# Linear layers and perceptrons of a graph network in groups of four tiles, with two buffers each

## The chip, the cores and the metric

The kernel runs on one core of a Trainium2 chip. The metric is the device time of one execution in microseconds (us). Three runs of the kernel before gave a median of 7633.78 us (7623.94 to 7659.19).

## What is computed

Four graph layers work on the same 6250 nodes with 64 features and the same 200000 edges. Each layer first normalizes the node features, applies a relu and adds its result to `x`:

- layer 0: two GATv2 convolutions (`x @ Wl.T + bl` and `x @ Wr.T + br`, then a score, a softmax and a sum over the edges of each node), the second with a skip layer `x @ Wskip.T + bskip`;
- layer 1: GIN, the sum over neighbours, then a perceptron `maximum(h @ W1 + b1, 0) @ W2 + b2` and a batch norm;
- layer 2: attention along the edges with `qk` and `v` from linear layers, then an output layer `out @ o_w.T + o_b`;
- layer 3: two GCN convolutions, of which the first has 128 hidden features, so that its weight and the second's form one more perceptron.

All of it is float32 at the interface.

## The kernel before

The node features lie in SBUF as 49 tiles (`NT`) of 128 nodes (`P`), each 128x64. A dense layer needs each tile transposed first, since TensorE contracts over partitions. TensorE (PE) does this by a multiplication with the identity, the result lands in PSUM, an engine copies it to SBUF (`ht`, whose 65th row of ones carries the bias), PE multiplies it with the weight, and an engine copies the product out.

`linear` (L178 to L224) does this in 7 rounds of 7 tiles (`TB`), each engine in a hardware loop (`Fori`). In a round VectorE (DVE) copies the seven tiles to `stage` (L199), PE transposes them (L212), ScalarE (ACT) copies them to `ht` (L224), PE multiplies them (L216) and DVE copies the product out (L201). `stage`, `ht` and the PSUM tiles exist once, so a round ends before the next one's first transpose. A float32 matmul shows up as two MATMUL records and two weight loads. `linear` is called five times: for the two GATv2 convolutions and for `qkv` with 128 output columns, for the skip layer and the attention's output with 64.

`mlp` (L1076 to L1138) has the same rounds with two products: after the copy to `ht` by ACT (L1136), PE makes the first product in two pieces of 512 and 384 columns (L1125), ACT applies the relu (L1138), PE makes the second (L1129), and DVE copies it out (L1109). It is called twice, in GIN and in GCN.

Each of these is a phase. A phase's engines end at a common barrier, and GpSimd (POOL) then clears the phase's semaphores one by one; the next phase starts behind a second barrier. So the phases never overlap.

The two long phases are the edge passes of the GATv2 convolutions (`gat_edges`), one for each convolution, from the same source function. Their engines run hardware loops of 8 edge groups a turn. DVE's loop (L769) has 49 turns in each pass, every turn with eight unrolled groups: masks for the edges (L736, L737), the running maximum (L757 to L765) and, woven in, the counting of the adjacency (L699, L700) with a small inner loop per group. A short second loop (L771) follows. gat1's `linear` stands ahead of the first pass, gat2's `linear` between the two passes, and the other five touched stages behind the second.

The instructions of an engine lie in memory, and the engine's sequencer fetches them by DMA. The trace names the queues of these fetches "instruction": q8 carries packets of PE, q14 those of the other engines.

Of the kernel before, what the change touches and what calls it, by code (L numbers as in the profile page):

```python
# [12 lines left out]
F32 = mybir.dt.float32  # L13
# [4 lines left out]
ACT = mybir.ActivationFunctionType  # L18
AX = mybir.AxisListType

P = 128
N = 6250
D = 64
E = 200000
NT = -(-N // P)
# [4 lines left out]
EP = NG * GE  # L30
NGC = -(-NG // P)
NGP = NGC * P
TB = 7
RING = 8
DRAIN = 5
HB = 2 * NT
# [137 lines left out]
            act.activation(sd[:, 0:NT], var[:, 0:NT], ACT.Sqrt).then_inc(s_sd, 1)  # L174


@phase
def linear(nc, k, tag, h, w_d, width, out, ident):  # L178

    s_w, s_one = k.sem(tag + "_w"), k.sem(tag + "_one")  # L180
    s_stage, s_tr, s_ht, s_mm = (k.sem(tag + x) for x in ("_staged", "_turned", "_ht", "_mm"))
    s_out = k.sem(tag + "_out")
    with ExitStack() as own:
        w_sb = k.sb(tag + "_w_sb", [D + 1, width], F32, own)
        stage = k.sb(tag + "_stage", [P, TB, D], F32, own)
        ht = k.sb(tag + "_ht_sb", [D + 1, TB * P], F32, own)
        turned = k.ps(tag + "_tp", [P, 1024], F32, own)
        made = k.ps(tag + "_mp", [P, 1024], F32, own)
        block = own.enter_context(nc.Block())

        @block.sync
        def _(sp):
            sp.dma_start(w_sb[:], w_d).then_inc(s_w, 16)

        @block.vector
        def _(dve):
            dve.memset(ht[D:D + 1, :], 1.0).then_inc(s_one, 1)
            with dve.Fori(0, NT // TB) as i:
                dve.tensor_copy(stage[:], h[:, bass.ds(i * TB, TB), :]).then_inc(s_stage, 1)  # L199
                dve.wait_ge(s_mm, i + 1)  # L200
                dve.tensor_copy(out[:, bass.ds(i * TB, TB), 0:width],  # L201
                                made[:, 0:TB * P].rearrange("p (t f) -> p t f", f=P)[:, :, 0:width]).then_inc(s_out, 1)

        @block.tensor
        def _(pe):
            pe.wait_ge(s_w, 16)
            pe.wait_ge(s_one, 1)
            with pe.Fori(0, NT // TB) as i:
                pe.wait_ge(s_stage, i + 1)
                pe.nop(nofuse=True)  # L210
                for j in range(TB):
                    last = pe.transpose(turned[0:D, j * P:(j + 1) * P], stage[:, j, :], ident[:])  # L212
                last.then_inc(s_tr, 1)
                pe.wait_ge(s_ht, i + 1)
                for j in range(TB):
                    last = pe.matmul(made[:, j * P:j * P + width], ht[:, j * P:(j + 1) * P], w_sb[:],  # L216
                                     start=True, stop=True)
                last.then_inc(s_mm, 1)

        @block.scalar  # L220
        def _(act):
            with act.Fori(0, NT // TB) as i:
                act.wait_ge(s_tr, i + 1)
                act.activation(ht[0:D, :], turned[0:D, 0:TB * P], ACT.Copy).then_inc(s_ht, 1)  # L224


@phase
# [847 lines left out]
@phase  # L1075
def mlp(nc, k, tag, h, wa_d, hid, wb_d, bias_row, out, ident):  # L1076

    s_w, s_one, s_stage, s_tr, s_ht, s_m1, s_h2, s_mm = (k.sem(tag + x) for x in (
        "_w", "_one", "_staged", "_turned", "_ht", "_first", "_hidden", "_mm"))
    kb = hid + bias_row  # L1080
    nodes = TB * P
    cut = [(0, 512), (512, nodes)]
    with ExitStack() as own:
        wa = k.sb(tag + "_wa", [D + 1, hid], F32, own)
        wb = k.sb(tag + "_wb", [kb, D], F32, own)
        stage = k.sb(tag + "_stage", [P, TB, D], F32, own)
        ht = k.sb(tag + "_ht_sb", [D + 1, nodes], F32, own)
        h2 = k.sb(tag + "_h2_sb", [kb, nodes], F32, own)
        turned = k.ps(tag + "_tp", [P, 1024], F32, own)
        hidden = k.ps(tag + "_hp", [P, 1024], F32, own)  # L1090
        made = k.ps(tag + "_mp", [P, 512], F32, own)
        block = own.enter_context(nc.Block())

        @block.sync
        def _(sp):
            sp.dma_start(wa[:], wa_d).then_inc(s_w, 16)
            sp.dma_start(wb[:], wb_d).then_inc(s_w, 16)

        @block.vector
        def _(dve):  # L1100
            dve.memset(ht[D:D + 1, :], 1.0)
            if bias_row:
                dve.memset(h2[hid:hid + 1, :], 1.0)
            dve.drain().then_inc(s_one, 1)
            with dve.Fori(0, NT // TB) as i:
                dve.tensor_copy(stage[:], h[:, bass.ds(i * TB, TB), :]).then_inc(s_stage, 1)
                dve.wait_ge(s_mm, i + 1)
                dve.nop(nofuse=True)
                dve.tensor_copy(out[:, bass.ds(i * TB, TB), 0:D],  # L1109
                                made[:, 0:TB * D].rearrange("p (t f) -> p t f", f=D))  # L1110
                dve.drain()

        @block.tensor
        def _(pe):
            pe.wait_ge(s_w, 32)
            pe.wait_ge(s_one, 1)
            with pe.Fori(0, NT // TB) as i:
                pe.wait_ge(s_stage, i + 1)
                pe.nop(nofuse=True)
                for j in range(TB):  # L1120
                    last = pe.transpose(turned[0:D, j * P:(j + 1) * P], stage[:, j, :], ident[:])
                last.then_inc(s_tr, 1)
                pe.wait_ge(s_ht, i + 1)
                for a, b in cut:
                    last = pe.matmul(hidden[0:hid, a:b], wa[:], ht[:, a:b], start=True, stop=True)  # L1125
                last.then_inc(s_m1, 1)
                pe.wait_ge(s_h2, i + 1)
                for j in range(TB):
                    last = pe.matmul(made[:, j * D:(j + 1) * D], h2[:, j * P:(j + 1) * P], wb[:], start=True, stop=True)  # L1129
                last.then_inc(s_mm, 1)  # L1130

        @block.scalar
        def _(act):
            with act.Fori(0, NT // TB) as i:
                act.wait_ge(s_tr, i + 1)
                act.activation(ht[0:D, :], turned[0:D, 0:nodes], ACT.Copy).then_inc(s_ht, 1)  # L1136
                act.wait_ge(s_m1, i + 1)
                act.activation(h2[0:hid, :], hidden[0:hid, 0:nodes], ACT.Relu).then_inc(s_h2, 1)  # L1138


@phase
# [302 lines left out]
def build(nc, ins, out_d, stage):  # L1444
    ctx = ExitStack()
    with ctx:
# [29 lines left out]
        with ExitStack() as lay:  # L1476
            plan = Counting(k, lay)
            adjacency_plan(nc, k, ins["dst_row"], ins["src_c"], ins["dst_c"], mm_d, wt_d, plan)
            g = node("g_sb", lay)
            for n in (1, 2):  # L1480
                tag = f"gat{n}"
                with ExitStack() as edges:
                    with ExitStack() as own:
                        xlr = node(tag + "_xlr", own, 2 * D)
                        linear(nc, k, tag + "_lin", h if n == 1 else g, ins[f"wlr{n}"], 2 * D, xlr, ident)
                        gat_tables(nc, k, tag + "_tab", xlr, rows_d, xr_d)
                    acc = k.sb(tag + "_acc", [P, HB, D + 1], F32, edges)
                    top = k.sb(tag + "_top", [P, HB], F32, edges)
                    gat_edges(nc, k, tag, ins["ea"], ins["src_g"], dst16_d.rearrange("(g e) -> g e", e=GE), code_d,
                              rows_d, xr_d, ins[f"we{n}"], ins[f"att{n}"], acc, top, ident, iota_node, turns, plan, adj_d, n - 1)  # L1490
                    gat_merge(nc, k, tag, acc, top)
                    if n == 1:
                        gat_mean(nc, k, acc, g, vec["bo1"], stats)
                    else:
                        with ExitStack() as own:
                            skip = node("skip", own)
                            linear(nc, k, "skip", h, ins["wskip"], D, skip, ident)
                            gat_mean(nc, k, acc, g, vec["bo2"], stats, skip)
                if n == 1:
                    if stage == "gat1":  # L1500
                        return store_nodes(nc, k, g, out_d)
                    norm("in1", g, g, relu_in=True)
                else:
                    norm("in2", g, g, relu_in=True, add_to=x)
# [19 lines left out]
        with ExitStack() as own:  # L1524
            qkv = node("qkv", own, 2 * D)
            linear(nc, k, "qkv_lin", h, ins["w_qkv"], 2 * D, qkv, ident)
            attention(nc, k, adj_d, qkv, z, identb)
            linear(nc, k, "o_lin", z, ins["w_o"], D, qkv, ident)
            add_pair(nc, k, z, qkv, h)
# [104 lines left out]
```

## Time and profile before

| what | value |
|---|---|
| median of three runs | 7633.78 us |
| profiled execution, its own time | 7641.26 us |
| span of that execution | 7639.6 us |
| PE busy in the span | 6058.3 us (79%) |
| DVE busy | 4479.3 us (59%) |
| POOL busy | 3066.7 us (40%) |
| ACT busy | 2207.8 us (29%) |
| mean granted PE clock | 0.888 |

A busy share is a mean over stages with different limits; PE's 79% doesn't mean that PE bounds every stage. The granted clock is 1.00 or 0.50: PE runs at 2.4 GHz or 1.2 GHz. Most of the span is the two edge passes, from about 300 to 4950 us; the seven stages that the change touches take about 50 us each, the two perceptrons about 80 us each.

### The profile page before, as it was taken

What the parts mean: (1) busy time and instruction counts of PE and PEld (TensorE: products, weight loads), DVE (VectorE), ACT (ScalarE), POOL (GpSimd) and SP (SyncE); (2) the same over time, 40 slices, a digit from 0 to 9 for tenths busy, and PEclk for the clock granted to TensorE, in tenths of its full rate; (3) what the DMA queues carried; (4) which work ended last, traced back from release to release, by engine and by line L of the source; (5) the groups of instructions that cost most, each with busy time, mean ns of one, the idle gap of its engine ahead of it and who ended that gap; (6) DMA issues with size and microseconds to landing.
All of it is one profiled execution on the core that took longest, in us unless ns stands there. A gap on an engine that the chain in (4) does not pass through costs nothing. (4 is left out here: it accounts for less than half of the span.)

```text
span 7639.6 us, 196513 instructions
## 1 busy us (share of the span) xinstructions
PE 6058.3 (79%) x49346; PEld 4698.8 (62%) x49347; DVE 4479.3 (59%) x14619; ACT 2207.8 (29%) x4895; POOL 3066.7 (40%) x3216
## 2 busy tenths in 40 slices
PE   0588888888888828999999999839429999994867
PEld 0366666666666626666666666637328999984756
DVE  5466666666666657777777777651346666664111
ACT  0133333333333303443343443300003333330000
POOL 0266666666666607777777777600000000000000
PEclk9989999989999959999999999969558988996979
DMA  1233333333333414444444444329002211113848
GB/s 40 55 91 91 92 92 92 94 91 92 92 94 93 100 27 98 103 110 102 103 110 103 102 103 108 95 69 319 25 0 76 75 68 67 67 59 120 293 140 281
DMA packets 794974, 770.08 MB, mean 101 GB/s; under 512 B 389381, under 2 KB 730157, under 8 KB 782133
## 3 DMA queue, kind: packets, MB, share of 16 engines
q1 hardware_dynamic: 672791, 583.75, 26.6%
q0 software_dynamic: 102400, 105.06, 7.5%
q10 hardware_dynamic: 19488, 78.68, 2.5%
q14 instruction: 274, 2.24, 0.1%
q8 instruction: 21, 0.34, 0.0%
HBM read 678.14 MB, written 88.81 MB: 100 GB/s over the span
## 5 line engine op out<-in xcount | busy, mean ns | idle before, releaser
L658 POOL DMA_INDIRECT gat_rows<-rows_scr,gat_idx x3200 | 3061.1, 957 | 1797.3 <-DMA gat_xr<-xr_scr 905.8
L793 ACT ACTIVATE gat_weights<-gat_masked,gat_newtop 128x512 f32<-128x512 f32 x800 | 577.2, 722 | 2462.8 <-DVE gat_fall L762 2201.8
L863 PE MATMUL gat_counts<-adj_hot_key,adj_hot_lo 128*128 128x392 bf16 x2416 | 771.9, 347 | 476.7 <-DVE adj_hot_key L700 393.7
L700 DVE TENSOR_SCALAR adj_hot_key<-adj_iota_key,adj_winbase,adj_key 128x392 bf16<-128x392 int16 x2416 | 955.1, 395 | 11.4 <-issue 11.3
L901 PE MATMUL gat_sps<-gat_relu,gat_att 128*128 128x256 f32 x3200 | 935.8, 416 | 0.0
L863 PEld LDWEIGHTS gat_counts<-adj_hot_key,adj_hot_lo 128*128 128x128 bf16 x2416 | 236.5, 98 | 1042.2 <-DVE adj_hot_key L700 509.0
L918 PE MATMUL gat_aps<-gat_rows,gat_weightsT 128*128 128x65 f32 x6400 | 853.1, 279 | 10.3 <-DVE gat_acc L741 10.3
L918 PEld LDWEIGHTS gat_aps<-gat_rows,gat_weightsT 128*128 128x128 f32 x6400 | 829.5, 202 | 12.8 <-DVE gat_acc L741 12.7
L699 DVE TENSOR_SCALAR adj_hot_lo<-adj_iota_lo,adj_low 128x128 bf16<-128x128 int16 x2416 | 656.3, 272 | 239.2 <-issue 217.0
L736 DVE TENSOR_SCALAR gat_hit<-gat_dstb,iota_node 128x512 bf16<-128x512 int16 x800 | 295.4, 369 | 801.0 <-issue 536.9
L1316 PE MATMUL at_o<-at_v,at_wt 128*128 128x65 f32 x4802 | 690.7, 291 | 69.5 <-DVE at_wt L1371 67.7
L1316 PEld LDWEIGHTS at_o<-at_v,at_wt 128*128 128x128 f32 x4802 | 634.7, 206 | 84.8 <-DVE at_wt L1371 84.7
L901 PEld LDWEIGHTS gat_sps<-gat_relu,gat_att 128*128 128x128 f32 x3200 | 560.1, 195 | 190.7 <-issue 144.8
L886 PE MATMUL gat_mps<-gat_ea,gat_we 128*128 128x256 f32 x1600 | 550.1, 427 | 117.9 <-issue 117.9
L1018 PE MATMUL gcn_sum_b<-parts,gcn_sum_adj 128*128 128x193 bf16 x4802 | 455.2, 249 | 151.1 <-DMA gcn_sum_adj<-adj_scr 146.2
L757 DVE CUSTOM_DVE_ANT_0 gat_masked<-gat_sps,gat_miss 128x512 f32<-128x512 f32 x800 | 542.4, 678 | 41.7 <-PE gat_sps L901 41.4
L1346 ACT ACTIVATE at_ex<-at_s 128x512 f32<-128x512 f32 (+1 forms) x637 | 359.7, 573 | 666.3 <-PE at_s L1326 659.8
L1018 PEld LDWEIGHTS gcn_sum_b<-parts,gcn_sum_adj 128*128 128x128 bf16 x4802 | 386.0, 98 | 220.2 <-DMA gcn_sum_adj<-adj_scr 201.4
L801 ACT ACTIVATE gat_weightsT<-gat_tps 128x512 f32<-128x512 f32 x800 | 478.3, 598 | 124.2 <-issue 123.0
L911 PE MATMUL gat_tps<-ident,gat_weights 128*128 128x128 f32 x3200 | 507.8, 284 | 0.3 <-ACT gat_weightsT L801 0.2
L893 PE MATMUL gat_mps<-ident,gat_rows 128*64 128x128 f32 x6400 | 506.3, 282 | 0.0
L1324 PE MATMUL at_s<-at_query,at_src 128*128 128x128 bf16 x2401 | 466.0, 230 | 1.9 <-DVE at_query L1358 1.9
(321 smaller groups left out, 8488.0 us busy)
## 6 DMA issues: line engine op xcount, KB each, us to landing
gcn_sum_adj<-adj_scr SPq DMA_DIRECT2D x686, 224.0 KB, 4.0
gat_dstb<-dst_scr SPq DMA_DIRECT2D x800, 128.0 KB
gat_ea<-in_ea SPq DMA_DIRECT2D x800, 128.0 KB
gin_sum_adj<-adj_scr SPq DMA_DIRECT2D x343, 224.0 KB, 4.0
at_adj<-adj_scr SPq DMA_DIRECT2D x49, 1568.0 KB, 6.6
adj_scr<-adj_tiles ACTq DMA_DIRECT2D x48, 1568.0 KB
gat_rows<-rows_scr,gat_idx POOLq DMA_INDIRECT x3200
gat_xr<-xr_scr SPq DMA_DIRECT2D x1600, 24.0 KB
```

The source lines that it names most:

```text
L658: pool.indirect_dma_start(rows[:, u, c, 0:ROW], None, rows_d, bass.IndirectOffsetOnAxis(ap=idx[:, u, c:c + 1], axis=0)).then_inc(s_g[u], 16)
L699: dve.tensor_scalar(plan.hot_lo[:, slot, :], plan.iota_lo[:], plan.low[:, bass.ds(c, 1)], None, ALU.is_equal)
L700: dve.tensor_scalar(plan.hot_key[:, slot, :], plan.iota_key[:], plan.winbase[:, bass.ds(w, 1)], plan.key[:, bass.ds(c, 1)], ALU.add, ALU.i ...
L757: dve.tensor_tensor_reduce(masked[:, j, :], sps[j][:], miss[:, (u - 2) % 4, :], 1.0, CEIL, ALU.add, ALU.min, accum_out=gmax[:, j:j + 1])
L793: act.activation(wts[:, j, :], masked[:, j, :], ACT.Exp, bias=newtop[:, j:j + 1], scale=-1.0)
L863: return pe.matmul(bank[:, 0:WD * NT], plan.hot_lo[:, slot, :], plan.hot_key[:, slot, :], start=start, stop=False)
L886: pe.matmul(mps[j][:, 0:GE // 2], we[:], ea[:, v, :], start=True, stop=False)
L901: last = pe.matmul(sps[j][:, h * (GE // 2):(h + 1) * (GE // 2)], att[:, h, :], relu[:, j, :], start=True, stop=True)
L911: last = pe.transpose(tps[:, c * P:(c + 1) * P], wts[:, j, c * P:(c + 1) * P], ident[:])
L918: last = pe.matmul(aps[:, 0:D + 1], wtsT[:, j, c * P:(c + 1) * P], rows[:, v, c, 0:D + 1], start=(c == 0), stop=(c == GC - 1))
L1018: last = pe.matmul(banks[b][:, 0:W], adj[:, c, j * P:(j + 1) * P], parts[:, hi, :], start=(hi == 0), stop=(hi == NT - 1))
L1316: last = pe.matmul(ops[b][:, 0:D + 1], wt[:, j % 4, (c - a) * P:(c - a + 1) * P], v1[:, c, :], start=(c == 0), stop=(c == NT - 1))
```

## The change

`linear` and `mlp` are rewritten as pipelines over 13 groups: twelve of four tiles (`TG`) and one of a single tile. The loops are unrolled: each engine's instructions for all groups stand one after the other. `stage` and its copy are gone; PE transposes the tiles of `h` directly. `ht`, `h2` and every PSUM tile exist twice, and group `g` uses buffer `g % 2`. PE's order is turn(0), then the waits for weights and ones, then turn(g), apply(g-1) in `linear`, and turn(g), first(g-1), second(g-2) in `mlp`. In `mlp` the copy of the transposed tiles moves from ACT to DVE, and ACT keeps the relu. A writer waits for the last reader of its buffer two groups back. The core of the diff for `linear`:

```diff
-        stage = k.sb(tag + "_stage", [P, TB, D], F32, own)
-        ht = k.sb(tag + "_ht_sb", [D + 1, TB * P], F32, own)
-        turned = k.ps(tag + "_tp", [P, 1024], F32, own)
-        made = k.ps(tag + "_mp", [P, 1024], F32, own)
+        ht = k.sb(tag + "_ht_sb", [D + 1, 2, TG * P], F32, own)
+        turned = [k.ps(f"{tag}_tp{j}", [P, TG * P], F32, own) for j in range(2)]
+        made = [k.ps(f"{tag}_mp{j}", [P, TG, P], F32, own) for j in range(2)]
...
+            def turn(g):
+                a, z = groups[g]
+                if g >= 2:
+                    pe.wait_ge(s_ht, g - 1)
+                for t in range(a, z):
+                    op = pe.transpose(turned[g % 2][0:D, (t - a) * P:(t - a + 1) * P], h[:, t, :], ident[:])
+                op.then_inc(s_turned, 1)
+
+            def apply(g):
+                a, z = groups[g]
+                pe.wait_ge(s_ht, g + 1)
+                if g >= 2:
+                    pe.wait_ge(s_out, g - 1)
+                for t in range(a, z):
+                    op = pe.matmul(made[g % 2][:, t - a, 0:width], ht[:, g % 2, (t - a) * P:(t - a + 1) * P], w_sb[:],
+                                   start=True, stop=True)
+                op.then_inc(s_made, 1)
+
+            turn(0)
             pe.wait_ge(s_w, 16)
             pe.wait_ge(s_one, 1)
...
+            for g in range(1, last + 1):
+                turn(g)
+                apply(g - 1)
+            apply(last)
...
+            for g, (a, z) in enumerate(groups):
+                act.wait_ge(s_turned, g + 1)
+                if g >= 2:
+                    act.wait_ge(s_made, g - 1)
+                n = (z - a) * P
+                act.activation(ht[0:D, g % 2, 0:n], turned[g % 2][0:D, 0:n], ACT.Copy).then_inc(s_ht, 1)
+
+        @block.vector
+        def _(dve):
+            dve.memset(ht[D:D + 1, :, :], 1.0).then_inc(s_one, 1)
+            for g, (a, z) in enumerate(groups):
+                dve.wait_ge(s_made, g + 1)
+                dve.tensor_copy(out[:, a:z, 0:width], made[g % 2][:, 0:z - a, 0:width]).then_inc(s_out, 1)
```

and of `mlp`, the order on PE and on DVE:

```diff
+            for g in range(1, last + 3):
+                if g <= last:
+                    turn(g)
+                if 1 <= g <= last + 1:
+                    first(g - 1)
+                if g >= 2:
+                    second(g - 2)
...
+            for g, (a, z) in enumerate(groups):
+                n = (z - a) * P
+                dve.wait_ge(s_turned, g + 1)
+                if g >= 2:
+                    dve.wait_ge(s_first, g - 1)
+                dve.tensor_copy(ht[0:D, g % 2, 0:n], turned[g % 2][0:D, 0:n]).then_inc(s_ht, 1)
+                if g >= 2:
+                    give(g - 2)
+            give(last - 1)
+            give(last)
```

## Rows read from the trace of the kernel before

**Rows 1.** Windows of skip and GIN's perceptron: busy us by engine, PEclk, DMA, GB/s.
```profile
4983.00:5036.00 53.00, 34.44 (x147) 28.83 (x147) 7.37 (x15) 6.38 (x7) 0.00 (x0) 0.50 0.00 0
5370.00:5456.00 86.00, 57.18 (x175) 34.13 (x175) 8.79 (x17) 12.75 (x14) 0.00 (x0) 0.50 0.00 1
```

**Rows 2.** Timeline of skip's first round: start, length, engine, line, idle before it.
```profile
4986.19 1.67 PE L212 MATMUL skip_tp<-ident,skip_stage 128*64 128x128 f32 x7 [29.83 <-DMA skip_w_sb<-in_wskip]
4987.89 0.91 ACT L224 ACTIVATE skip_ht_sb<-skip_tp 64x896 f32<-64x896 f32 x1 [22.39 <-PE skip_tp L212]
4988.86 3.06 PEld L216 LDWEIGHTS skip_mp<-skip_w_sb,skip_ht_sb 65*128 65x128 f32 x14 [1.46 <-ACT skip_ht_sb L224]
4988.86 3.25 PE L216 MATMUL skip_mp<-skip_w_sb,skip_ht_sb 65*128 65x64 f32 x14 [1.00 <-ACT skip_ht_sb L224]
...
4993.30 1.68 PE L212 MATMUL skip_tp<-ident,skip_stage 128*64 128x128 f32 x7 [1.20 <-DVE skip_stage L199]
```

**Rows 3.** Timeline of the first round of GIN's perceptron.
```profile
5373.16 1.68 PE L1121 MATMUL gin_mlp_tp<-ident,gin_mlp_stage 128*64 128x128 f32 x7 [9.09 <-DVE gin_mlp_stage L1106]
...
5375.84 3.25 PE L1125 MATMUL gin_mlp_hp<-gin_mlp_ht_sb,gin_mlp_wa 65*64 65x512 f32 x4 [1.00 <-ACT gin_mlp_ht_sb L1136]
...
5379.12 0.91 ACT L1138 ACTIVATE gin_mlp_h_sb<-gin_mlp_hp 64x896 f32<-64x896 f32 x1 [3.34 <-PE gin_mlp_hp L1125]
...
5380.08 3.25 PE L1129 MATMUL gin_mlp_mp<-gin_mlp_wb,gin_mlp_h_sb 65*128 65x64 f32 x14 [1.00 <-ACT gin_mlp_h_sb L1138]
...
5385.08 1.68 PE L1121 MATMUL gin_mlp_tp<-ident,gin_mlp_stage 128*64 128x128 f32 x7 [1.75 <-DVE gin_mlp_stage L1106]
```

**Rows 4.** DMA queue q14, packets, MB, share: 358 to 2650 us, then 2911.5 to 4918.
```profile
q14 instruction: 241, 1.97, 0.2%
...
q14 instruction: 2, 0.02, 0.0%
```

**Rows 5.** Timeline of DVE at turns' ends: four in the first pass, one in the second.
```profile
2506.80 0.15 DVE L765 COPY gat_top<-gat_newtop 128x1 f32 x1
...
2555.37 0.15 DVE L765 COPY gat_top<-gat_newtop 128x1 f32 x1
2559.97 0.35 DVE L736 TENSOR_SCALAR gat_hit<-gat_dstb,iota_node 128x512 bf16<-128x512 int16 x1 [4.45 <-issue]
...
2601.75 0.15 DVE L765 COPY gat_top<-gat_newtop 128x1 f32 x1
...
2913.51 0.35 DVE L736 TENSOR_SCALAR gat_hit<-gat_dstb,iota_node 128x512 bf16<-128x512 int16 x1 [1.69 <-PE gat_mps L893]
```

**Rows 6.** Line 765, eight a turn: ns, first and last start; first pass, second pass.
```profile
L765 DVE COPY gat_top<-gat_newtop x385: 153/154/156, 358.1 to 2649.7; 128x1 f32 x193
...
L765 DVE COPY gat_top<-gat_newtop x385: 153/154/156, 2911.7 to 4917.8; 128x1 f32 x193
```

**Rows 7.** Lines 212, 201 and 1109: ns least/median/most, first and last start.
```profile
L212 PE MATMUL gat_lin_tp<-ident,gat_lin_stage x49: 392/417/421, 191.1 to 238.6; 128*64 128x128 f32 x49
...
L201 DVE COPY gat_xlr<-gat_lin_mp x7: 1092/1092/1092, 197.3 to 243.6; 128x896 f32 x7
...
L201 DVE COPY skip<-skip_mp x7: 625/625/625, 4992.2 to 5034.9; 128x448 f32 x7
...
L1109 DVE COPY z_sb<-gin_mlp_mp x7: 625/625/625, 5383.4 to 5454.8; 128x448 f32 x7
...
L1109 DVE COPY h_sb<-gcn_mlp_mp x7: 624/625/626, 7265.3 to 7337.8; 128x448 f32 x7
```

**Rows 8.** DMA queue q14 in two narrow windows: 55.5 to 56 and 7361 to 7363.
```profile
q14 instruction: 1, 0.01, 6.9%
...
q14 instruction: 1, 0.01, 1.0%
```

**Rows 9.** Windows within the attention, columns as in rows 1.
```profile
5930.00:5944.00 14.00, 14.00 (x99) 14.00 (x97) 6.29 (x11) 2.99 (x5) 0.00 (x0) 0.52 0.06 26
5944.00:5952.00 8.00, 7.96 (x94) 7.82 (x92) 4.91 (x10) 2.67 (x5) 0.00 (x0) 0.99 0.00 0
```

More of the change, by code:

```diff
@@ L32 @@
 NGP = NGC * P
-TB = 7
+TG = 4
 RING = 8
@@ L174, in _, with tile_groups @@
             act.activation(sd[:, 0:NT], var[:, 0:NT], ACT.Sqrt).then_inc(s_sd, 1)
+def tile_groups():
+    return [(a, min(a + TG, NT)) for a in range(0, NT, TG)]
 @phase
@@ L180, in linear @@
     s_w, s_one = k.sem(tag + "_w"), k.sem(tag + "_one")
-    s_stage, s_tr, s_ht, s_mm = (k.sem(tag + x) for x in ("_staged", "_turned", "_ht", "_mm"))
-    s_out = k.sem(tag + "_out")
+    s_turned, s_ht, s_made, s_out = (k.sem(tag + x) for x in ("_turned", "_ht", "_made", "_out"))
+    groups = tile_groups()
+    last = len(groups) - 1
     with ExitStack() as own:
         w_sb = k.sb(tag + "_w_sb", [D + 1, width], F32, own)
-        stage = k.sb(tag + "_stage", [P, TB, D], F32, own)
-        ht = k.sb(tag + "_ht_sb", [D + 1, TB * P], F32, own)
-        turned = k.ps(tag + "_tp", [P, 1024], F32, own)
-        made = k.ps(tag + "_mp", [P, 1024], F32, own)
+        ht = k.sb(tag + "_ht_sb", [D + 1, 2, TG * P], F32, own)
+        turned = [k.ps(f"{tag}_tp{j}", [P, TG * P], F32, own) for j in range(2)]
+        made = [k.ps(f"{tag}_mp{j}", [P, TG, P], F32, own) for j in range(2)]
         block = own.enter_context(nc.Block())
@@ L193, in _ @@
             sp.dma_start(w_sb[:], w_d).then_inc(s_w, 16)
+        @block.tensor
+        def _(pe):
+            def turn(g):
[15 more added lines that the diff above has]
+            turn(0)
+            pe.wait_ge(s_w, 16)
+            pe.wait_ge(s_one, 1)
+            for g in range(1, last + 1):
+                turn(g)
+                apply(g - 1)
+            apply(last)
@@ L195, in _ @@
+        @block.scalar
+        def _(act):
+            for g, (a, z) in enumerate(groups):
[4 more added lines that the diff above has]
+                act.activation(ht[0:D, g % 2, 0:n], turned[g % 2][0:D, 0:n], ACT.Copy).then_inc(s_ht, 1)
         @block.vector
         def _(dve):
[L197 to L224, printed above, removed]
+            dve.memset(ht[D:D + 1, :, :], 1.0).then_inc(s_one, 1)
+            for g, (a, z) in enumerate(groups):
+                dve.wait_ge(s_made, g + 1)
+                dve.tensor_copy(out[:, a:z, 0:width], made[g % 2][:, 0:z - a, 0:width]).then_inc(s_out, 1)
 @phase
@@ L1076, in mlp @@
 def mlp(nc, k, tag, h, wa_d, hid, wb_d, bias_row, out, ident):
-    s_w, s_one, s_stage, s_tr, s_ht, s_m1, s_h2, s_mm = (k.sem(tag + x) for x in (
-        "_w", "_one", "_staged", "_turned", "_ht", "_first", "_hidden", "_mm"))
+    s_w, s_one, s_turned, s_ht, s_first, s_hidden, s_made, s_out = (k.sem(tag + x) for x in (
+        "_w", "_one", "_turned", "_ht", "_first", "_hidden", "_made", "_out"))
     kb = hid + bias_row
-    nodes = TB * P
-    cut = [(0, 512), (512, nodes)]
+    groups = tile_groups()
+    last = len(groups) - 1
     with ExitStack() as own:
@@ L1085, in mlp @@
         wb = k.sb(tag + "_wb", [kb, D], F32, own)
[L1086 to L1091, printed above, removed]
+        ht = k.sb(tag + "_ht_sb", [D + 1, 2, TG * P], F32, own)
+        h2 = k.sb(tag + "_h2_sb", [kb, 2, TG * P], F32, own)
+        turned = [k.ps(f"{tag}_tp{j}", [P, TG * P], F32, own) for j in range(2)]
+        hidden = [k.ps(f"{tag}_hp{j}", [P, TG * P], F32, own) for j in range(2)]
+        made = [k.ps(f"{tag}_mp{j}", [P, 512], F32, own) for j in range(2)]
         block = own.enter_context(nc.Block())
@@ L1097, in _, with turn, first, second @@
             sp.dma_start(wb[:], wb_d).then_inc(s_w, 16)
+        @block.tensor
+        def _(pe):
+            def turn(g):
+                a, z = groups[g]
+                if g >= 2:
+                    pe.wait_ge(s_ht, g - 1)
+                for t in range(a, z):
+                    op = pe.transpose(turned[g % 2][0:D, (t - a) * P:(t - a + 1) * P], h[:, t, :], ident[:])
+                op.then_inc(s_turned, 1)
+            def first(g):
+                a, z = groups[g]
+                n = (z - a) * P
+                pe.wait_ge(s_ht, g + 1)
+                if g >= 2:
+                    pe.wait_ge(s_hidden, g - 1)
+                pe.matmul(hidden[g % 2][0:hid, 0:n], wa[:], ht[:, g % 2, 0:n], start=True, stop=True).then_inc(s_first, 1)
+            def second(g):
+                a, z = groups[g]
+                pe.wait_ge(s_hidden, g + 1)
+                if g >= 2:
+                    pe.wait_ge(s_out, g - 1)
+                for t in range(a, z):
+                    op = pe.matmul(made[g % 2][:, (t - a) * D:(t - a + 1) * D], h2[:, g % 2, (t - a) * P:(t - a + 1) * P],
+                                   wb[:], start=True, stop=True)
+                op.then_inc(s_made, 1)
+            turn(0)
+            pe.wait_ge(s_w, 32)
+            pe.wait_ge(s_one, 1)
+            for g in range(1, last + 3):
[3 more added lines that the diff above has]
+                    first(g - 1)
+                if g >= 2:
+                    second(g - 2)
@@ L1099, in _ @@
+        @block.scalar
+        def _(act):
+            for g, (a, z) in enumerate(groups):
+                n = (z - a) * P
+                act.wait_ge(s_first, g + 1)
+                if g >= 2:
+                    act.wait_ge(s_made, g - 1)
+                act.activation(h2[0:hid, g % 2, 0:n], hidden[g % 2][0:hid, 0:n], ACT.Relu).then_inc(s_hidden, 1)
         @block.vector
         def _(dve):
-            dve.memset(ht[D:D + 1, :], 1.0)
+            dve.memset(ht[D:D + 1, :, :], 1.0)
             if bias_row:
-                dve.memset(h2[hid:hid + 1, :], 1.0)
+                dve.memset(h2[hid:hid + 1, :, :], 1.0)
@@ L1104, in _ @@
             dve.drain().then_inc(s_one, 1)
[L1105 to L1138, printed above, removed]
+            def give(g):
+                a, z = groups[g]
+                dve.wait_ge(s_made, g + 1)
+                dve.tensor_copy(out[:, a:z, 0:D], made[g % 2][:, 0:(z - a) * D].rearrange("p (t f) -> p t f", f=D)
+                                ).then_inc(s_out, 1)
@@ L1141, in batch_norm @@
+            for g, (a, z) in enumerate(groups):
+                n = (z - a) * P
+                dve.wait_ge(s_turned, g + 1)
+                if g >= 2:
+                    dve.wait_ge(s_first, g - 1)
+                dve.tensor_copy(ht[0:D, g % 2, 0:n], turned[g % 2][0:D, 0:n]).then_inc(s_ht, 1)
+                if g >= 2:
+                    give(g - 2)
+            give(last - 1)
+            give(last)
 @phase
```

## The prediction

> **What bounds the kernel now.** I read the windows of the seven stages that the change touches first (two of them stand in [rows 1]): PE is busy for two thirds of the stretch (34.44 of 53 us, 57.18 of 86), no other engine for more than a sixth, and DMA moves next to nothing. So these stages are bound by hand-offs, not by an engine. The timeline of one round [rows 2] shows the chain. PE transposes seven tiles in 1.67 us, ACT copies them in 0.91 while PE stands for 1.00, PE multiplies for 3.25, DVE copies the result out and stages the next tiles, and PE has stood 1.20 more when it starts again. `mlp` has one link more [rows 3]: PE stands 1.00 and 1.00 for ACT and 1.75 for DVE in each round. Every stage lies between barriers, so what it loses or gains is the kernel's, one to one.
>
> Then I read who fetches instructions, since the change unrolls loops. Of the two edge passes, which run the same source, the first moves 241 packets on the instruction queue in 48 turns of its loop, five a turn; the second moves 2 in 48 turns [rows 4]. At a turn's start DVE stands 4.45 us with no releaser in the first pass, and 1.69 us for PE in the second [rows 5]. A turn takes (2649.7-358.1)/48 = 47.74 us in the first and (4917.8-2911.7)/48 = 41.79 in the second [rows 6].
>
> **The change, linear stages.** Before, from the first transpose to the last copy's end: 243.6+1.09-191.1 = 53.6 us for gat1's stage, 5034.9+0.63-4986.19 = 49.3 for skip [rows 2, 7]. Width 128 runs three times (gat1, gat2, qkv), width 64 twice (skip, o_lin). After, PE runs turn(g), apply(g-1) without a pause if ACT and DVE keep up. A transpose costs (1.67-0.42)/6 = 0.208 us, where 0.42 is the last one's own length, and a matmul record 3.06/14 = 0.219, by the weight loads beside it [rows 2, 7]; a tile has two such records. The 45 transposes left once the weights are in (the first four move ahead of that wait) are 9.4 us, 98 records 21.4, the last group's hand-off and copy 0.6: 31.4. That saves 22.2 three times and 17.9 twice, 102.4 us. What hides the copies: a group is PE work of 4x0.208 + 8x0.219 = 2.6 us, while ACT's copy of four tiles is about 4/7 of 0.91 and DVE's about 4/7 of 1.09. Were that cover gone, each of 13 groups would show the present 1.00 us. The new waits (ACT for its buffer's matmuls, PE for copies two groups back) have only later groups of the same stage queued behind them. With the stage copy gone, PE itself is what is late. The longer memset (1x1024 for 1x896) lies beside the weights' DMA; without that cover it is some 0.1 us. No DMA is added or moved on SP's queue; POOL clears six semaphores for seven, which I put at nothing.
>
> **The change, mlp stages.** Before: 5454.8+0.63-5373.16 = 82.3 us for gin; gcn's copies spread over 72.5 us where gin's spread over 71.4, so 83.4 [rows 3, 7]. After: 9.4 for the transposes; the first layer's 49x128 columns at 3.25 us for 896, less the pipeline's tail, so 3.0 for 896, are 21.0; the second layer 98x0.219 = 21.4; the tail 0.6: 52.4. That saves 29.9 and 31.0, with gin's first transposes no longer behind a stage copy (0.4) 61.5 in all. DVE takes over the copy of the transposes; by its 128x448 copy of 0.63 [rows 7] about 0.7 for 512 columns, with the result copy of 0.4 it has 1.1 in a group's 4.4 us of PE: hidden. ACT keeps one relu, 4/7 of 0.91: hidden too. Bounds for all seven stages: 0.1 us exposed at each of 13 groups, 9 us less; on the other side the clock (rival two). Sum: 164 us saved.
>
> **The change: code that moves.** The list of DVE's instructions in the program of the kernel before (jumps that fall through left out) puts the loop of the first pass at 287 to 655 and that of the second at 968 to 1336, 369 long each. A packet is 1.97 MB/241 = 8.2 KB [rows 4]. The queue serves other engines too, but 17 of its packets follow DVE: on straight code one comes at DVE's instruction 67, one at 190, the last at 2113 (the first and the last of the 17 in [rows 8]), 128 instructions apart. The lowest remainder at which one comes is 61, so I take blocks to begin at 61 plus multiples of 128, or up to 4 earlier. The first pass's loop then lies in four blocks (from 189, 317, 445, 573), the second's in exactly three (from 957, 1085 and 1213 up to 1341, with five to spare). Four blocks are fetched anew each turn, with one beyond them: the five packets. Three stay. That is how I explain why the passes differ.
>
> A `linear` before has 9 DVE instructions (memset, move, and seven in its loop); after it has 14 (memset and 13 copies, each wait carried by its copy). Two of them precede the second pass, so its loop moves by 10, to 978 to 1346, and runs 6 to 10 instructions into a fourth block. So I expect it to be fetched anew at each of its 48 branches back, as the first pass's is. The first pass moves by 5, to 292, and stays in four.
>
> What a branch costs there: at least 4.45-1.69 = 2.76 us, if only DVE's stand counts [rows 5]; at most 5.95, the whole difference of the turns [rows 6]. Turns of the first pass alternate, 48.57 and 46.38 [rows 5]. I read the long ones as standing a second time at the second block, which begins 30 instructions on. After the change it begins 107 instructions on, time enough; so I take the short turns: 46.38-41.79 = 4.6, or with half the alternation off the mean, 47.74-1.10-41.79 = 4.85; 4.7 between. This holds also what PE loses after such a stand. 48x4.7 = 226; the ends are 132 and 286.
>
> The Trainium skill ("Runtime: NRT & Kernel Launch", section Instruction fetch mechanics) says that a taken branch to a page that isn't held stops the engine until it has been fetched; it gives 32 KiB held, in blocks of 16 KiB. The first half agrees with the 4.45 us stand; the packets of 8.2 KB differ from the second, and they decide. By the coarser blocks alone the same 226 would fall due or not at another offset.
>
> **Sum.** The profiled execution took 7641.3 us (span 7639.6); the median shown is 7633.8, 7.5 less. 7641.3 - 164 + 226 = 7703, less 7.5: **7695**. Its own range is 7595 (price 132) to 7765 (price 286, and the 9).
>
> **Rivals.** One, on the other side: the second pass keeps its loop. It is decided at the edge of one block. For it speaks that I know the edge to a few instructions only, and infer what is held from two passes; against it, that 10 is twice the slack and that one source shows 241 packets against 2. Time: 7641.3-164-7.5 = 7470. Chance 0.18.
>
> Two: PE's clock rises in the rebuilt stages, which run at 0.50 now [rows 1]. At 5944 PE does 94 matmuls in 8 us at 0.99, just after 99 in 14 us at 0.52, though busy for all of these [rows 9]: busy time alone doesn't lift it. The width-128 stages would give their array the most to do; half of 31 us less the hand-offs is some 13 each, 39 in all: 7656 with the refetch, 7431 without. Chance 0.07, and 0.03 inside rival one.
>
> The Trainium skill ("TensorE: Matmul & The Clock Gate", Part 1: The HAM clock gate) has the slow clock as a default that activity lifts. By that alone all seven would rise, some 15 us each or more; the 14 us at 0.52 with PE busy throughout speak against it.
>
> Three: the pipelines don't overlap, and PE shows its 1.00 us in each group of each stage: 13x7 = 91 back, 7786. Two buffers of everything speak against it; for it, that mlp's first(g-1) needs DVE, which may stand in an earlier give. Chance 0.03.
>
> **Chances.** Forecast 0.72, rival one 0.18, two 0.07, three 0.03. A measurement of this kernel tells about 0.5%, 38 us, from no change. Within the forecast I give 0.72 to over 7672 (a price above 203), 0.25 to no change, 0.03 to less. Slower: 0.52+0.03 = 0.55; same 0.18+0.05 = 0.23; faster 0.02+0.18+0.02 = 0.22. Without rival one over 2 in 10 would be left out, so the range reaches down to it: 7460 to 7770.
>
> **What would show it.** Right: PE without idle between groups, stages of about 31 and 52 us; five instruction packets a turn in the second pass, DVE standing over 4 us at its turn's start, turns near 46.5 us. Wrong: a handful of packets and turns of 41.8 us there, or a clock of 1.00 in the stages.

## The result and the profile after

The changed kernel takes 7731.0 us (median of 9 runs, 7701.1 to 7743.7) against 7632.2 us (10 runs): 1.0124 times the time before, 95% interval 1.0108 to 1.014. It is slower by 99 us, although each of the seven rebuilt stages is faster.

The profiled execution has a span of 7741.4 us, 101.8 more than before. First the rebuilt stages, in windows of the changed kernel: gat2's, skip's and GIN's (busy us of PE, of its weight loads, of DVE, ACT and POOL, then PEclk, DMA share, GB/s).

```profile
2744.00:2778.00 34.00, 31.75 (x147) 29.37 (x147) 9.57 (x15) 7.36 (x13) 0.00 (x0) 0.50 0.01 2
5208.00:5241.00 33.00, 30.47 (x147) 28.59 (x147) 6.23 (x14) 7.38 (x13) 0.00 (x0) 0.50 0.01 1
5574.00:5634.00 60.00, 57.60 (x173) 31.87 (x173) 15.96 (x29) 7.36 (x13) 0.00 (x0) 0.50 0.00 1
```

PE is now busy for over nine tenths of each of these stages, where it was for two thirds in [rows 1]. A group of the skip layer in the timeline of the changed kernel answers to [rows 2]:

```profile
5213.15 1.06 PE L208 MATMUL skip_tp<-ident,h_sb 128*64 128x128 f32 x4
...
5214.00 1.81 PE L217 MATMUL skip_mp<-skip_w_sb,skip_ht_sb 65*128 65x64 f32 x8
5214.25 0.59 ACT L236 ACTIVATE skip_ht_sb<-skip_tp 64x512 f32<-64x512 f32 x1 [1.86 <-PE skip_tp L208]
...
5215.60 1.06 PE L208 MATMUL skip_tp<-ident,h_sb 128*64 128x128 f32 x4
...
5215.85 0.42 DVE L243 COPY skip<-skip_mp 128x256 f32<-128x256 f32 x1 [2.03 <-PE skip_mp L217]
```

PE's rows carry no idle time in this steady part of the stage; a group of four tiles takes 5215.60-5213.15 = 2.45 us, and ACT and DVE wait for PE. Then the second edge pass. Queue q14 in its 48 turns, the copy that ends each of its 385 groups, and DVE at one turn's start in the changed kernel (as in [rows 4 to 6]):

```profile
q14 instruction: 241, 1.97, 0.3%
```
```profile
L784 DVE COPY gat_top<-gat_newtop x385: 153/154/156, 2891.1 to 5143.5; 128x1 f32 x193
```
```profile
2941.61 0.35 DVE L755 TENSOR_SCALAR gat_hit<-gat_dstb,iota_node 128x512 bf16<-128x512 int16 x1 [4.40 <-issue]
```

2 packets have become 241, the 1.69 us for PE a stand of 4.40 us with no releaser (over the 48 turns the median is 4.77 us for 1.66), and a turn takes (5143.5-2891.1)/48 = 46.93 us for 41.79. That is 246 us. Windows over the two second passes, of the kernel before and of the changed one, show what else goes with it:

```profile
2912.00:4918.00 2006.00, 1865.56 (x13853) 1321.33 (x13852) 1472.60 (x5816) 801.62 (x1921) 1467.82 (x1536) 0.98 0.43 104
```
```profile
2892.00:5143.00 2251.00, 1973.26 (x13844) 1402.28 (x13838) 1483.83 (x5814) 806.92 (x1918) 1467.95 (x1536) 0.92 0.39 94
```

DVE, ACT and POOL have the same work. PE is the busiest engine of the pass (1865.56 of 2006 us before), and its two columns hold nearly the whole loss. It stands idle for 277.7 us instead of 140.4, 137 us more, and it is busy 108 us longer for about as many matmuls, at a mean granted clock of 0.92 for 0.98. That is 2.9 and 2.2 us of each turn. Two windows of one turn of the changed kernel show both parts, first PE idle behind DVE's stand, then PE busy again at half the clock:

```profile
2939.50:2943.30 3.80, 0.00 (x0) 0.00 (x0) 1.47 (x7) 0.00 (x0) 2.88 (x4) 1.00 0.48 105
2944.40:2947.80 3.40, 3.40 (x16) 3.18 (x15) 2.10 (x9) 1.80 (x4) 2.49 (x3) 0.50 0.14 25
```

By the clock records of the traces, the granted clock falls to 0.50 in every one of the 48 turns here, 4.3 to 7.4 us behind the copy that ends the turn before, for 8.0 us a turn in the mean. In the second pass of the kernel before it falls in 11 of 48 turns, 1.5 us a turn in the mean.

The account of the 101.8 us, from how far the ends of the stages and of the passes' turns lie from each other in the two traces: gat1 -22.4, gat2 -22.7, skip -20.9, GIN -26.3, qkv -23.2, o_lin -20.5, GCN -30.8, together -166.8; the second pass +246.3; the first pass +24.0; the rest -1.7.

### The profile page after: what moved, and what is told of

It reads as the page before. It is cut to its first block and busy times, and to the rows that moved or that the text cites. A ratio compares the mean times of both kernels' runs of the same rounds, so it can differ in the third digit from the quotient of the medians.

```text
span 7741.4 us, 196115 instructions
## 1 busy us (share of the span) xinstructions
PE 6156.3 (80%) x49342; PEld 4784.8 (62%) x49343; DVE 4492.4 (58%) x14638; ACT 2208.0 (29%) x4923; POOL 3067.3 (40%) x3216
## 5 line engine op out<-in xcount | busy, mean ns | idle before, releaser
L920 PE MATMUL gat_sps<-gat_relu,gat_att 128*128 128x256 f32 x3200 | 955.0, 423 | 0.0
L937 PE MATMUL gat_aps<-gat_rows,gat_weightsT 128*128 128x65 f32 x6400 | 882.1, 285 | 8.2 <-DVE gat_acc L760 8.2
L937 PEld LDWEIGHTS gat_aps<-gat_rows,gat_weightsT 128*128 128x128 f32 x6400 | 860.9, 209 | 10.3 <-DVE gat_acc L760 10.1
L905 PE MATMUL gat_mps<-gat_ea,gat_we 128*128 128x256 f32 x1600 | 566.0, 438 | 116.3 <-issue 116.3
L930 PE MATMUL gat_tps<-ident,gat_weights 128*128 128x128 f32 x3200 | 526.6, 291 | 0.7 <-ACT gat_weightsT L820 0.7
```

What stands on the lines that cost most here:

```text
L905: pe.matmul(mps[j][:, 0:GE // 2], we[:], ea[:, v, :], start=True, stop=False)
L920: last = pe.matmul(sps[j][:, h * (GE // 2):(h + 1) * (GE // 2)], att[:, h, :], relu[:, j, :], start=True, stop=True)
L930: last = pe.transpose(tps[:, c * P:(c + 1) * P], wts[:, j, c * P:(c + 1) * P], ident[:])
L937: last = pe.matmul(aps[:, 0:D + 1], wtsT[:, j, c * P:(c + 1) * P], rows[:, v, c, 0:D + 1], start=(c == 0), stop=(c == GC - 1))
```

## The experiments

Theory: the second pass is slower because of where DVE's loop lies in the instruction memory, and for nothing else. Rival: the pipelines slow it, by what they leave in the memories or by the other engines' longer code. A DVE drain serves as an instruction without effect.

**The changed kernel with the second pass moved back into three blocks.**

```diff
+                for _ in range(pad * g // len(groups), pad * (g + 1) // len(groups)):
+                    dve.drain()
                 dve.wait_ge(s_made, g + 1)
```

with pad 112 in gat2's layer, 0 elsewhere.

> The changed kernel with 112 drains more in VectorE's part of gat2's linear layer, spread between its copies, which are idle there: the second pass's loop begins at VectorE's instruction 1090 instead of 978, five into a block, and lies in three blocks again. Theory (code position): the second pass moves a handful of instruction packets instead of 242, its turn falls from 46.9 to about 41.8 us, 48 x 5.1 = 246 us come back: about 7485 us. Rival (the pipelines themselves slow the second pass, by what they leave in the memories or by their other engines' code): the turn stays near 46.9, about 7731 to 7740 us.

Measured: 7472.3 us, 0.9777 of the kernel before (0.9761 to 0.9793). The second pass of this run:

```profile
q14 instruction: 2, 0.02, 0.0%
```
```profile
L786 DVE COPY gat_top<-gat_newtop x385: 153/154/156, 2877.5 to 4879.1; 128x1 f32 x193
```

(4879.1-2877.5)/48 = 41.70 us a turn. With the whole pipeline in place and 112 more instructions, the loss is gone. The rival falls.

**The kernel before, shifted as the change shifts it.**

```diff
             dve.memset(ht[D:D + 1, :], 1.0).then_inc(s_one, 1)
+            for _ in range(pad):
+                dve.drain()
             with dve.Fori(0, NT // TB) as i:
```

with pad 5 in gat1's and 5 in gat2's layer.

> The kernel before with five drains in VectorE's part of each of the two GATv2 linear layers, nothing else: both passes' loops begin where they begin in the changed kernel (292 and 978). Theory: the second pass fetches 242 packets and takes 46.9 us a turn, and the first gets its 0.5 us a turn more as in the changed kernel: 7632 + 246 + 24 = about 7900 us. If the first pass's 24 us has another cause: 7880. Rival (the pipelines' doing): 7632 to 7634 us.

Measured: 7902.3 us, 1.0351 (1.0329 to 1.0373). Ten instructions that do nothing cost some 260 us. The second pass moves 241 packets:

```profile
L767 DVE COPY gat_top<-gat_newtop x385: 153/154/156, 2909.9 to 5153.6; 128x1 f32 x193
```

46.74 us a turn. The first pass, at 292 here as in the changed kernel, took 47.71 us a turn, no more than before. So its 24 us in the changed kernel's execution are not simply its five instructions.

**One half of the change at a time.**

> The kernel before with the new perceptrons alone; both stand behind the passes, so no pass moves. Theory: gin's stage saves 26 and gcn's 31 us as in the changed kernel's trace: 7632 - 57 = about 7575 us, 2 packets in the second pass. Rival: the second pass loses time here too (about 7820 us).

> The changed kernel with the old perceptrons: new linear layers alone. Theory: five stages save 22.4, 22.7, 20.9, 23.2 and 20.5 = 110 us and both passes stand as in the changed kernel (+246 +24): 7632 - 110 + 270 = about 7790 us. Rival: if the passes' loss came from the perceptrons' code, about 7522 us.

Measured: perceptrons alone 7582.0 us, 0.9925 (0.9908 to 0.9943), with 2 packets in the second pass; linear layers alone 7805.2 us, 1.0208 (1.0183 to 1.0233), with 241. The perceptrons stand behind both passes and can only win. The linear layers win some 110 us in their own stages and lose more in a stage that isn't theirs.

**Both passes in three blocks.** The first pass was in four blocks in every kernel so far. In the changed kernel the pads are 30 and 82; in the kernel before 35 and 87, so that the loops begin at 322 and 1090 in both.

> The changed kernel with 30 drains in gat1's linear layer and 82 in gat2's, on VectorE between its copies: the loops begin at 322 and 1090, each five into a block, so both lie in three blocks. Theory: both passes run at 41.7 to 41.8 us a turn with a few instruction packets; the first one gains 48 x 6.2 = 298 us on top of the first experiment's 7472: about 7175 us. Rival (the first pass is slower for other reasons, such as its own data): 7472 us.

> The kernel before with 35 and 87 drains in the two GATv2 linear layers, ahead of their loops: the loops begin at 322 and 1090, as in the experiment beside it. Theory: the first pass goes from 47.7 to 41.8 us a turn, 48 x 5.9 = 283 us, less some 5 us for the drains, which nothing hides here: about 7350 us. The difference to the experiment beside it is then the pipelines alone, some 170 us. Rival: 7635 us.

Measured: 7181.2 us for the changed kernel, 0.9415 (0.9394 to 0.9435), and 7346.8 us for the one before, 0.9634 (0.9613 to 0.9656). The first pass of the changed kernel with both loops moved, now with 2 packets:

```profile
L786 DVE COPY gat_top<-gat_newtop x385: 153/154/156, 332.0 to 2328.5; 128x1 f32 x193
```

41.59 us a turn for 48.24. The first pass had never been slower by its work; it is the same loop at another address. Between the two runs, with no refetch in either, lies about what the pipelines alone are worth: 7346.8-7181.2 = 166 us, near the account's 166.8. Some 4 us of it are the drains of the kernel before: from the first pass's end to gat2's first transpose it takes 99.8 us with them and 95.4 without.

**The edge, one instruction wide.** The kernel before with 4 and with 5 drains in gat2's layer.

> The kernel before with four drains in gat2's linear layer: the second pass's loop goes from 968-1336 to 972-1340. The block's edge was read as 1341, up to 4 earlier. If the edge is 1341 the loop still fits: 2 packets, 41.8 us a turn, about 7632 us. If it is 1340 or earlier: about 242 packets, 46.9 us a turn, about 7875 us.

> The kernel before with five drains in gat2's linear layer: the second pass's loop is at 973-1341, one instruction further than in the run with four, which still fitted. Theory (a block begins at 1341): about 242 packets in the second pass, turns of 46.9 us, about 7875 us. If the edge lies later: 2 packets, about 7635 us.

Measured, in single runs: 7639.8 and 7916.1 us. The second passes with 4 and with 5:

```profile
L767 DVE COPY gat_top<-gat_newtop x385: 153/154/157, 2905.2 to 4911.6; 128x1 f32 x193
```
```profile
L767 DVE COPY gat_top<-gat_newtop x385: 152/154/157, 2914.9 to 5189.3; 128x1 f32 x193
```

41.80 and 47.38 us a turn, 2 and 242 packets. One drain costs 48 x 5.58 = 268 us in the pass, and 276 us between the two runs. With 5 only the branch itself, instruction 1341, lies in the fourth block, and that is enough. A turn's start in the run with 5:

```profile
2969.36 0.42 DVE L738 TENSOR_SCALAR gat_hit<-gat_dstb,iota_node 128x512 bf16<-128x512 int16 x1 [5.47 <-issue]
```

The stand is 5.47 us here for 4.40 in the changed kernel, whose branch is the sixth instruction of the fourth block (medians over 48 turns: 5.86 and 4.77). My reading, argued and not tested apart: the block beyond has just been ordered when the branch comes, and the block that the branch leads to queues behind it. The packets' starts don't settle it: the later of the two starts 1.3 us behind the branch in both runs, in the median.

**A near second block.** The kernel before with 107 drains in gat2's layer.

> The kernel before with 107 drains in gat2's linear layer: the second pass's loop is at 1075-1443, in four blocks, with the second block's edge (1085) only 10 instructions behind its start; in the changed kernel it is 107 behind. Theory of the prediction (a near second block makes VectorE stand twice in alternate turns): turns above 46.9 us, as the first pass's 47.7 to 48.2 with its edge 25 to 30 on, so 7632 + 48 x 6.2 + 7 for the drains = about 7935 us. Rival (the first pass's extra comes from its own data): turns of 46.9, about 7885 us.

Measured: 7956.1 us in a single run; the second pass:

```profile
L767 DVE COPY gat_top<-gat_newtop x385: 152/154/156, 2906.0 to 5226.4; 128x1 f32 x193
```

48.34 us a turn for 46.7 to 47.4 with the second block far. The direction is the theory's, and the second pass is now slower than the first one's 47.6 in the same run. So the first pass's longer turns are explained by the place of its second block, not by its own data.

The stand at the second block can be seen by itself in the kernel before. In the long turn of [rows 5], which ends at 2555.37, the instruction of L699 at which it falls waits 0.83 us with no releaser; in the short turn behind it the same instruction, at 2562.13, has no such wait:

```profile
2515.49 0.25 DVE L699 TENSOR_SCALAR adj_hot_lo<-adj_iota_lo,adj_low 128x128 bf16<-128x128 int16 x1 [0.83 <-issue]
```

Counted by DVE's records from the loop's first instruction, the step to the instruction 30 behind it takes 1.05 us in the mean of the first pass before, that to the 25th behind 1.38 us in the changed kernel, and that to the 10th behind 2.71 us in this run; in the changed kernel's second pass the step to the 107th takes 0.44 us. Those are the places where the second block was reckoned to begin; in passes without refetch the same steps take 0.04 to 0.15 us. PE's idle time in this pass is 357.6 us for 277.7 with the block 107 on, and its busy time is not longer (1962 for 1973 us).

**GIN's narrow weight.** On the kernel with both loops moved:

```diff
-        wa = k.sb(tag + "_wa", [D + 1, hid], F32, own)
+        wa = k.sb(tag + "_wa", [D + 1, P], F32, own)
...
-            sp.dma_start(wa[:], wa_d).then_inc(s_w, 16)
+            sp.dma_start(wa[:, 0:hid], wa_d).then_inc(s_w, 16)
...
+            if hid < P:
+                dve.memset(wa[:, hid:P], 0.0)
```

> The experiment with both loops in three blocks, and GIN's first weight widened from 64 to 128 columns, the added ones zero; their rows of the product are not read. In the changed kernel GIN's group takes 4.65 us against GCN's 4.16, and its weight loads of 64 columns start only with their matmul. Theory (a weight of 65x64 isn't loaded ahead between its neighbours): GIN's group takes 4.16 us, 13 x 0.49 = 6 us less for its stage (59.2 to about 53), total 6 us less than the experiment beside it. Rival (the 0.49 comes from the copies' hand-offs): the group stays at 4.65 us and the total the same.

Measured: 7176.2 us, 0.9405 (0.9387 to 0.9423); the total can't be told from the 7181.2 beside it, but the stage can: 53.3 us for 59.2. GIN's first product with its weight loads, and the second product, in the changed kernel, and then with the wide weight:

```profile
5613.56 0.29 PEld L1134 LDWEIGHTS gin_mlp_hp<-gin_mlp_ht_sb,gin_mlp_wa 65*64 65x64 f32 x2 [0.38 <-issue]
5613.56 1.97 PE L1134 MATMUL gin_mlp_hp<-gin_mlp_ht_sb,gin_mlp_wa 65*64 65x512 f32 x2
...
5615.46 1.97 PE L1142 MATMUL gin_mlp_mp<-gin_mlp_wb,gin_mlp_h_sb 65*128 65x64 f32 x8
```
```profile
5016.94 1.92 PE L1136 MATMUL gin_mlp_hp<-gin_mlp_ht_sb,gin_mlp_wa 65*128 65x512 f32 x2
5018.65 1.81 PE L1144 MATMUL gin_mlp_mp<-gin_mlp_wb,gin_mlp_h_sb 65*128 65x64 f32 x8
```
```profile
5016.73 0.55 PEld L1136 LDWEIGHTS gin_mlp_hp<-gin_mlp_ht_sb,gin_mlp_wa 65*128 65x128 f32 x2
```

With 64 columns the first product's weight load begins with its matmul, at 5613.56; with 128 columns 0.21 us ahead of it, under the transposes (5016.73 before 5016.94). The step from the first product to the second falls from 1.90 to 1.71 us, and the group from 4.65 to 4.16.

## Why the prediction was right, and where it was off

- **Direction and mechanism.** The forecast was 7695, measured 7731. That the second pass's loop would leave its three blocks because two linear layers add five DVE instructions each was borne out to the instruction: the first experiment takes the loss away, the second makes it without the change, and the edge lies at 1341.
- **Price of a branch.** I took 4.7 us; it is 46.93-41.79 = 5.14 in this execution, so 246 us instead of 226. The reading behind the 4.7 does not hold. The second stand in alternate turns is there, but it is not why those turns are long: in the second pass before, which refetches nothing, the turns alternate all the same, 43.07 and 40.51 us in the mean, and the first pass alternates by 43.30 and 40.27 when the kernel before has it in three blocks. So 46.38-41.79 set a short turn against a mean, and that it came out within half a microsecond is partly luck. What a branch costs is PE's idle time, 2.9 us, and its slower matmuls, 2.2 us; that the lower clock follows from the stand is argued, as the clock was not changed by itself. By its own terms the low end of the range was 7641.3-164+132-7.5 = 7602, not 7595.
- **First pass.** The step "stays in four" put it at nothing. In the profiled execution it cost 24 us (48.24 for 47.74 a turn). In three other runs with the loop at 292 it took 47.71 to 47.96, in four with it at 287 from 47.57 to 47.83. PE's idle time parts the two places: 320 to 326 us in the four passes at 292, 304 to 313 in the five at 287, 14 us in the mean. That is the second block, 25 instead of 30 instructions behind the start, where the step rose from 1.05 to 1.38 us. The rest of the 24 is PE's busy time, 1970 to 1990 us at 292 and 1975 to 1984 at 287: that execution's spread.
- **Stages.** 164 us forecast (the perceptrons' terms add up to 61.3, not 61.5), 166.8 measured. That they agree so well is in part luck, as two terms were off against each other. The width-64 layers save 20.9 and 20.5, not 17.9: their group takes 2.45 us, not 2.6, which is some 1.6 us of the difference; the rest stays open. GIN saves 26.3, not 30.3: I priced the first product by its columns alone, and the exposed load of the 64-column weight costs 0.49 us a group, 5.9 us of the stage.
- **Rivals.** One, the loop kept, was wrong by those few instructions; its 7470 is what the first experiment measured (7472). Two: the granted clock stayed at 0.50 in the rebuilt stages, though PE is busy for 57.60 of GIN's 60 us; the Trainium skill's rule ("TensorE: Matmul & The Clock Gate", Part 1: The HAM clock gate), taken by busy time, finds no support in these stages. Three: PE shows no idle in its groups.
- **The Trainium skill** on fetching ("Runtime: NRT & Kernel Launch", section Instruction fetch mechanics) is borne out in that a taken branch to a page that isn't held stops the engine. Its 32 KiB agree as well: by my reading three blocks stay and one is ordered ahead, and four packets of 8.2 KB are 32 KiB (an estimate). Its blocks of 16 KiB are not what the queue moves: in the first pass before, single packets start at about the 38th, 177th and 304th instruction of a turn, each a little behind an edge of 128 (30, 158, 286).
- **Not decided.** The prediction let the packets of 8.2 KB decide what stays. No run tests that. If instructions were dropped in pairs of blocks, 256 from instruction 61 on, with two pairs held, every loop of these runs would fit or fail just as it does with three blocks of 128.

## What to carry to other kernels

Before a change of code that stands ahead of a long loop, count the loop's instructions and where it begins: here 369 instructions fit into three blocks of 128 only from 16 starting places in 128 (if pairs of blocks are what stays, into two pairs from 144 in 256), and a change that adds a few instructions anywhere ahead can move it out. Instruction packets in a window of the loop, and an engine that stands at its branch with no releaser, tell which case it is. Then padding can be worth more than the tuning itself: 112 drains, put where VectorE stands idle between two copies, took the changed kernel from 7731 to 7181 us.

## What the runs showed of the hardware that I had not expected

- One instruction without effect costs some 270 us (7639.8 to 7916.1 in single runs), when it pushes the last instruction of a loop into a fourth block.
- VectorE's stand at its branch costs TensorE more than the stand: the granted clock falls to 0.50 behind it in every turn, and 108 of the 246 us are PE's longer busy time.
- The nearer the second block lies behind the loop's start, the dearer the branch: about 5 us a turn with it 107 instructions on, 5.9 with 30, 6.5 with 10 (one run).
- GIN's weight of 65x64 is not loaded ahead of its matmul between its neighbours; padded to 65x128 it is, and GIN's stage takes 53.3 instead of 59.2 us though the product is twice as wide.
